# Exits and entries of two attentions in halves of tokens, another order at the causal entry, and a wait for each exponential tile

## The diff under test

The products still outstanding when the last group of B or C begins are done before that group's first transpose, so `C[0]` is complete. The exit of tokens 0 to 511 is then put between the tiles of the last group; tokens 512 to 1,023 follow after it. Norm, transposition and split of the next stage are done for each half, with the powers in more and smaller calls. At the causal entry the projections come in the order k = 0, 2, 1, and the first by halves, and so do the rotary products of VectorE. The first transposes of a group wait for the exponential of their own tile, not of all four. The matmuls of `keep_busy` become 4 + 6 for 16 at B's exit and 4 for 9 + 4 at C's.

```diff
-POWERS = [(2, 0), (1, 0), (2, 1), (1, 2), (1, 0), (1, 0)]
-SWIGLU_POWER, SEARCH_POWER, GELU_POWER = 1, 3, 4
+POWERS = [(0, 2, 0, 0, 4), (0, 1, 0, 4, 8), (1, 2, 0, 4, 8), (0, 1, 0, 0, 4), (0, 1, 0, 4, 8), (0, 2, 1, 0, 8), (0, 1, 2, 0, 8),
+          (0, 1, 0, 0, 8), (0, 1, 0, 0, 8)]
+SWIGLU_POWER, SEARCH_POWER, GELU_POWER = 4, 6, 7
...
+            if g == groups and a == 0 and flush:
+                steps += [("AV",) + t for t in waiting]
+                waiting.clear()
...
-            k, p = POWERS[n]
-            return nc.gpsimd.tensor_tensor(roots[:, 0:k], bases[:, 0:k], exponents[:, p:p + k], ALU.pow)
+            k0, k1_, p, c0, c1 = POWERS[n]
+            return nc.gpsimd.tensor_tensor(roots[:, k0:k1_, c0:c1], bases[:, k0:k1_, c0:c1],
+                                           exponents[:, p:p + k1_ - k0, c0:c1], ALU.pow)
...
-                        if j == 0:
-                            pe.wait_ge(self.s("probs"), 4 * x + 4)
                         self.wait_slot(pe, k)
                         for a in range(w // P, 4):
+                            if j == 0:
+                                pe.wait_ge(self.s("probs"), 4 * x + a + 1)
                             ins = nc.tensor.transpose(R[k % 2][:, chunk(a)], probs[:, x % 2, a, chunk(j)], ident[:])
                         ins.then_inc(self.s("turned"), 1)
+                        if tail and x == self.groups - 1:
+                            tail(j)
...
+                    def exit_spread(x, j):
+
+                        pe.wait_ge(sem(f"{x}_recip"), j + 1)
+                        pe.wait_ge(sem(f"{x}_context"), 2 * j + 1)
+                        for i in range(4):
+                            ins = nc.tensor.transpose(C[j][0:D, chunk(i)], exit_room(x)[:, (4 * j + i) * D:(4 * j + i + 1) * D], ident[:])
+                        ins.then_inc(sem(f"{x}_spread"), 1)
+
+                    def exit_out(x, j, w, k):
+
+                        pe.wait_ge(sem(f"{x}_context"), 2 * j + 2)
+                        for i in range(4):
+                            ins = mm(C[j][:, i * D:(i + 1) * D], fm2[0:k, chunk(4 * j + i)], w, start=True, stop=True)
+                        ins.then_inc(sem(f"{x}_out"), 1)
...
+                    def tail_b(j):
+
+                        if j == 3:
+                            exit_spread("B", 0)
+                        elif j == 5:
+                            pe.wait_ge(sem("padded"), 5)
+                            exit_out("B", 0, wout_b[:], D + 1)
+
                     AB.tensor(pe, scores_b, lambda x, j: v_pad[:, j, x // 2, :], fix_b, prepare_b,
-                              lambda: by_token(C[0], fm, wv_b[:], D + 1, D, sem("B_v")))
-                    normalise("B")
-                    pe.wait_ge(sem("B_context"), 2)
-                    pe.wait_ge(sem("padded"), 5)
-                    by_token(R[0], fm2, wout_b[:], D + 1, D, sem("B_out"))
-                    keep_busy(16)
-
-
-                    pe.wait_ge(sem("normalised"), 1)
-                    turn(xn, sem("x_turned"))
+                              lambda: by_token(C[0], fm, wv_b[:], D + 1, D, sem("B_v")), tail=tail_b)
+                    exit_spread("B", 1)
+                    exit_out("B", 1, wout_b[:], D + 1)
+                    keep_busy(4)
+                    turn_half(0, 1)
+                    keep_busy(6)
+                    turn_half(1, 2)
...
-                    pe.wait_ge(sem("C_rope"), 1)
-                    project_c(1, 0, [R[j][:] for j in range(2)])
-                    project_c(1, 1, [C[j][:] for j in range(2)])
-                    pe.wait_ge(sem("C_fm"), 2)
-                    project_c(0, 0, [S[0][:, half(j)] for j in range(2)])
-                    project_c(0, 1, [S[1][:, half(j)] for j in range(2)])
-                    pe.wait_ge(sem("C_rope"), 5)
+                    for j in range(2):
+                        pe.wait_ge(sem("C_rope"), j + 1)
+                        for x in range(2):
+                            mm(S[x][:, half(j)], c_lo[:, x, :], x_stack[:, half(j)], start=True, stop=False)
+                            mm(S[x][:, half(j)], qk_hi[:, 0, x, :], x_stack[:, half(j)], start=False, stop=True)\
+                                .then_inc(sem("C_proj"), 1)
+                    project_c(2, 0, [R[j][:] for j in range(2)])
+                    pe.wait_ge(sem("C_fm"), 4)
+                    project_c(2, 1, [C[j][:] for j in range(2)])
+                    pe.wait_ge(sem("C_rope"), 6)
+                    for x in range(2):
+                        project_c(1, x, [S[x][:, half(j)] for j in range(2)])
+                    pe.wait_ge(sem("C_rope"), 11)
                     by_token(C[0], fm, wv_c[:], D, 2 * DH, sem("C_v"))
...
-                    AC.tensor(pe, scores_c, lambda x, j: v_pad[:, j, x // 2, :])
-                    normalise("C")
-                    pe.wait_ge(sem("C_context"), 2)
-                    by_token(R[0], fm2, wo_c[:], D, D, sem("C_out"))
-                    keep_busy(9)
-
-
-                    pe.wait_ge(sem("normalised"), 2)
-                    turn(xn, sem("x_turned"))
...
+                    def tail_c(j):
+
+                        if j == 3:
+                            exit_spread("C", 0)
+                        elif j == 5:
+                            exit_out("C", 0, wo_c[:], D)
+
+                    AC.tensor(pe, scores_c, lambda x, j: v_pad[:, j, x // 2, :], tail=tail_c)
+                    exit_spread("C", 1)
+                    exit_out("C", 1, wo_c[:], D)
+                    turn_half(0, 3)
                     keep_busy(4)
-                    pe.wait_ge(sem("M_fm"), 2)
-                    by_token(R[0], fm, router[:], D, E, sem("M_logits"))
+                    turn_half(1, 4)
+                    for j in range(2):
+                        pe.wait_ge(sem("M_fm"), 2 * j + 1)
+                        for c in range(4 * j, 4 * j + 4):
+                            ins = mm(R[0][:, c * E:(c + 1) * E], fm[0:D, chunk(c)], router[:], start=True, stop=True)
+                        ins.then_inc(sem("M_logits"), 1)
...
+                    def context_half(x, j):
+                        att = {"B": AB, "C": AC}[x]
+                        act.wait_ge(sem(f"{x}_products"), att.t_until(att.groups - 2 + j))
+                        copy(context_sum[:, half(j)], C[j][D:P, :]).then_inc(sem(f"{x}_ctx_copied"), 1)
+
+                    softmax_of(AB, lambda n: T, tail=lambda j: context_half("B", 0) if j == 1 else None)
+                    context_half("B", 1)
...
+                    def exit_weights(x, j):
+                        att = {"B": AB, "C": AC}[x]
+                        dve.wait_ge(att.s("probs"), 4 * (att.groups - 1 + j))
+                        of_half = rsum[:].rearrange("p (h i) -> p h i", h=H)[:, :, 4 * j:4 * j + 4]
+                        step(v.reciprocal(of_half, of_half))
+                        by_chunk = rsum[:].rearrange("p (h i o) -> p i h o", h=H, o=1)[:, 4 * j:4 * j + 4]
+                        room = toks(sq[:]) if x == "B" else work[:]
+                        v.tensor_copy(room[:, 256 * j:256 * j + 256].rearrange("p (i h d) -> p i h d", i=4, h=H),
+                                      by_chunk.to_broadcast([P, 4, H, DH])).then_inc(sem(f"{x}_recip"), 1)
+
+                    def exit_sum(x, j):
+                        dve.wait_ge(sem(f"{x}_ctx_copied"), j + 1)
+                        v.tensor_tensor(context_sum[:, half(j)], C[j][0:D, :], context_sum[:, half(j)], ALU.add)\
+                            .then_inc(sem(f"{x}_context"), 1)
+
+                    def exit_scaled(x, j):
+                        dve.wait_ge(sem(f"{x}_spread"), j + 1)
+                        dve.wait_ge(sem(f"{x}_context"), 2 * j + 1)
+                        v.tensor_tensor(fm2[0:D, half(j)], context_sum[:, half(j)], C[j][0:D, :], ALU.mult)\
+                            .then_inc(sem(f"{x}_context"), 1)
...
+                            if x == 4 * AB.groups - 2:
+                                exit_weights("B", 0)
                         elif kind == "T":
                             AB.take_lo(dve, x, j)
-                    normalise("B")
-                    dve.wait_ge(sem("B_out"), 1)
+                            if x == AB.groups - 1:
+                                if j == 2:
+                                    exit_sum("B", 0)
+                                elif j == 4:
+                                    exit_weights("B", 1)
+                                    exit_scaled("B", 0)
+
+                    def into_causal(j):
+
+                        part = slice(4 * j, 4 * j + 4)
+                        dve.wait_ge(sem("B_out"), j + 1)
+                        step(v.tensor_tensor(h[:, part], C[j][:, 0:256].rearrange("p (c d) -> p c d", d=D), f_tok[:, part],
+                                             ALU.add))
+                        step(v.tensor_reduce(shift[:, part], h[:, part], X, ALU.add))
```

(149 more changed lines are left out.)

44 lines of the change are left out of this document (18 added, 26 removed).

## The program it belongs to

```python
# end of B; the residual follows
    attn = jax.nn.softmax(score, axis=-1)
    ctx = jnp.einsum('bhst,bthd->bshd', attn, v).reshape(B, S, D)
    return ctx @ Wout + bout
...
# start of C (its input is a layer norm of h)
    h = _rmsnorm(x, ln1_w)
    q = (h @ wq.T).reshape(Bx, Tx, NH, HD).transpose(0, 2, 1, 3)
    k = (h @ wk.T).reshape(Bx, Tx, NKV, HD).transpose(0, 2, 1, 3)
    v = (h @ wv.T).reshape(Bx, Tx, NKV, HD).transpose(0, 2, 1, 3)
...
    q = q * cos + _rotate_half(q) * sin
    k = k * cos + _rotate_half(k) * sin
...
# end of C, start of M
    x = x + y @ wo.T
    flat = _rmsnorm(x, ln2_w).reshape(-1, Cx)
    probs = jax.nn.softmax(flat @ router_w.T, axis=-1)
    tp, ti = jax.lax.top_k(probs, TOPK)
```

## The kernel as it stood

| | before |
|---|---|
| median of 3 runs | 2204.25 us (2202.81 to 2205.99) |
| the profiled execution | 2200.97 us, span 2199.2 us |
| busy TensorE / VectorE / ScalarE / GpSimd | 76% / 71% / 53% / 22% of the span |
| mean granted TensorE clock | 0.84 |

### One profiled run, no edit

How to read it: one execution, slowest core, us unless ns; L and a number is a source line. 1 busy time by engine, 2 the same in 40 slices (tenths; PEclk the granted TensorE clock), 3 DMA queues, 4 the chain that set the end, 5 groups by cost and what they waited for, 6 DMA issues and landing times. The chain is left out here.

```text
span 2199.2 us, 22761 instructions
## 1 busy us (share of the span) xinstructions
PE 1663.0 (76%) x7624; PEld 1200.0 (55%) x7624; DVE 1559.2 (71%) x2588; ACT 1172.8 (53%) x2042; POOL 489.8 (22%) x354
## 2 busy tenths in 40 slices
PE   4579877964869978884787988787387897877068
PEld 2368655633547856651555866564254785665044
DVE  5379676787468967769657977677756896766964
ACT  3147364475636627446563745555654572744646
POOL 5220001500640000421172000060145100023107
PEclk9779889886968979977887998997787798897578
DMA  7340200021042200003015020001103202001000
GB/s 279 100 101 11 87 1 6 20 82 44 6 103 56 80 15 1 5 20 115 10 33 125 12 89 1 6 20 58 68 0 88 74 12 85 1 0 58 0 11 5
DMA packets 33849, 103.59 MB, mean 47 GB/s; under 512 B 9114, under 2 KB 17628, under 8 KB 30253
## 3 DMA queue, kind: packets, MB, share of 16 engines
q1 hardware_dynamic: 32672, 99.07, 14.7%
q10 hardware_dynamic: 1053, 3.01, 0.4%
HBM read 67.27 MB, written 9.31 MB: 35 GB/s over the span
## 5 line engine op out<-in xcount | busy, mean ns | idle before, releaser
L829 DVE TENSOR_TENSOR probsT<-ring,probsT 128x512 fp32r<-128x512 f32 (+3 forms) x512 | 324.5, 638 | 117.1 <-ACT probsT L823 116.0
L823 ACT ACTIVATE probsT<-ring 128x512 fp32r<-128x512 f32 (+3 forms) x512 | 285.2, 557 | 208.1 <-PE ring L800 206.8
L800 PE MATMUL ring<-columns_sb,probs 128*128 128x128 f32 x1856 | 313.2, 291 | 81.0 <-ACT probs L1452 39.2
L943 POOL TENSOR_TENSOR probsT<-probs,probsT 128x512 fp32r<-128x512 f32 x224 | 291.0, 1299 | 185.1 <-ACT probsT L1293 168.3
L800 PEld LDWEIGHTS ring<-columns_sb,probs 128*128 128x128 f32 x1856 | 232.1, 149 | 168.1 <-DVE probsT L829 47.1
L1306 ACT ACTIVATE probs<-scores,nmax 128x1024 f32<-128x1024 f32 (+7 forms) x256 | 236.5, 924 | 69.2 <-DVE nmax L1533 69.2
L1533 DVE TENSOR_REDUCE nmax<-scores 128x1 f32<-128x1024 f32 (+7 forms) x256 | 252.4, 987 | 13.3 <-PE scores L1129 7.0
L501 POOL TENSOR_TENSOR st<-st,exponents 128x8 f32<-128x8 f32 (+1 forms) x24 | 49.5, 2062 | 844.2 <-DVE st L1527 686.4
L811 PE MATMUL context<-probsT,v_pad 128*128 128x512 f32 x448 | 202.8, 453 | 0.0
L1293 ACT ACTIVATE probsT<-probs 128x512 fp32r<-128x512 f32 x224 | 141.5, 632 | 88.8 <-PE context L1170 52.1
L814 PE MATMUL context<-probsT,v_pad 128*128 128x512 f32 x448 | 171.8, 384 | 0.7 <-DVE probsT L829 0.7
(11 more groups left out here) (373 smaller groups left out, 3630.5 us busy)
## 6 DMA issues: line engine op xcount, KB each, us to landing
region<-kept_m_hi SPq DMA_DIRECT2D x4, 2304.0 KB, 11.8
region<-kept_e_hi SPq DMA_DIRECT2D x4, 2048.0 KB, 9.3
region<-kept_m_lo SPq DMA_DIRECT2D x4, 1536.0 KB, 6.7
a_gate<-in_gateT SPq DMA_DIRECT2D x12, 512.0 KB, 3.5
halves<-in_gateT SPq DMA_DIRECT2D x12, 512.0 KB, 4.4
q_late<-q SPq DMA_DIRECT2D x16, 256.0 KB, 4.1
region<-kept_e_lo SPq DMA_DIRECT2D x4, 1024.0 KB, 4.8
region<-region SPq DMA_DIRECT2D x12, 256.0 KB, 4.5
```

Of the source, the lines that this page charges most:

```text
L800: ins = nc.tensor.transpose(R[k % 2][:, chunk(a)], probs[:, x % 2, a, chunk(j)], ident[:])
L823: nc.scalar.activation(probsT[:, 0, m % SPLIT, w:HALF], R[k % 2][:, w:HALF], ACT.Copy)\
L829: nc.vector.tensor_tensor(probsT[:, 1, m % SPLIT, w:HALF], R[k % 2][:, w:HALF], f(probsT[:, 0, m % SPLIT, w:HALF]), ALU.subtract).then_inc ...
L943: nc.gpsimd.tensor_tensor(probsT[:, 1, n % SPLIT, :], hidden[:, n % 3, :], f(probsT[:, 0, n % SPLIT, :]), ALU.subtract)\
```

## A guess before measuring

No engine was taken as full; short steps hopping between engines bound the path. Net 6.5, 3.8 and 2 us made 12.3 us a sequence, 49 us in all: 2155 us, raised to 2159 for costlier small operations, range 2140 to 2182.

## Measured

Faster: a run takes 1.1% less time than it did.

| | before | after |
|---|---|---|
| median | 2203.53 us (4 runs) | 2177.59 us (4 runs, 2177.43 to 2181.45) |
| ratio to the kernel before | | 0.9894, 95% interval 0.9882 to 0.9905 |
| span of the profiled execution | 2199.2 us | 2175.6 us |
| busy TensorE / VectorE / ScalarE / GpSimd | 76 / 71 / 53 / 22% | 76 / 72 / 54 / 23% |
| mean granted TensorE clock | 0.84 | 0.84 |

A forecast was written before the change was run, and what follows sets the result against it.

The forecast's parts named there:

- exits and entries: Exit of B to the causal scores, net 6.5 us a sequence, and exit of C to the router, net 3.8 us.
- the wait: Transposes waiting only for their own tile's exponential, in C and at B's last boundary: taken as 2 us a sequence.
- The direct part: At up to eight group boundaries of C, three of four transposes go ahead early: 0.35 us less each.
- VectorE was full as said: In B, where VectorE is full, the wait was said to gain only at the last boundary.
- From B's last remainder to the causal scores: Stretch to the first causal row maximum: 36.7 us becomes about 28 us by halves and new order.
- The exit of C to the router: Stretch behind C's last group: 16.1 us becomes about 10 us, with 2.2 us given back in the last group.
- The last groups: Work of half 0 between the last group's tiles lengthens B's by about 2.5 us, C's by 2.2 us.
- The net sums for the two exits: Shorter exits less longer last groups: 6.5 us a sequence for B, 3.8 us for C.
- The way to a slower kernel: 15 fewer fillers lower TensorE's clock from causal entry through C: some 15 us a sequence, about 2215 us; slower: 0.04.

## Review

### Why the prediction came out as it did

The kernel was forecast at 2159 us, range 2140 to 2182, and took 2177.59: faster, as said, and inside the range, but near its slow end. Of 12.3 us a sequence, 10.3 were expected from the exits and entries and 2 from the wait; the trace shows 2.4 from the exits and entries. Two errors of opposite sign cancelled in part, and it is partly luck that the time fell inside the range.

**The main cause of the measured gain is the wait for each tile's own exponential.** Put alone into the kernel before, it gave 2173.7 us, a ratio of 0.9871 (interval 0.9855 to 0.9888), where the whole change gave 0.9894. Taken out of the changed kernel, it left 2200.97 us, 0.9991 (0.9975 to 1.0007). So the halves of tokens, the weave of the first half (tokens 0 to 511) into the last group, and the new order of the causal entry together brought nothing measurable as they were written.

**The wait was said to bring 2 us a sequence; it brought 5.8 us with the rest of the change in place and 7.3 us alone.** The step that failed is the size. The direct part was right: ScalarE's idle time between the last exponential of a group and its first copy fell from 0.75 to 0.42 us, 0.33 us against the 0.35 us said, and all eight boundaries of C count, 2.6 us together. What was left out is gain where TensorE's granted clock was low. In C, with the wait alone, the clock was back at 1.00 some 8 us behind the first row maximum, where before it came back after 19 us, and the first groups gained another 2.2 us. In B, VectorE was full as said (12.62 us a group from the third to the seventh, before and after), but the first two groups gained 1.3 us, and there too the clock came back sooner. The Trainium skill, "TensorE: Matmul & The Clock Gate", Part 1, says that "the default state is throttled, and activity releases the throttle"; the trace agrees: before the change TensorE was busy 4.25 and 4.52 of 5 us in two windows at 0.50, and the granted clock then rose to 1.00. The early return in C is not the wait's alone: in the changed kernel with the wait taken out it came after 9 us too, and C's body took 59.97 us (61.60 before, 57.74 with the whole change). So of the 3.9 us that C's body gained, some 1.6 us come with the halves and the order, and 2.2 us with the wait.

**From B's last remainder to the causal scores the kernel was said to need 28 us in place of 36.7; it fell from 36.95 to 29.14 us on the mean.** The mechanism was right and nearly its size, though 1.1 us of it come with the wait (30.22 us without). What is missing is mostly a new wait of 2.54 us behind 16 filler matmuls, whose result nobody reads; with eight of them gone the stretch took 27.38 us and the kernel 2166.82 us. I had not asked whether fillers that fitted into the old entry fit into the shorter one.

**The exit of C to the router was said to fall by 6 us; it fell by 3.1 us, from 16.12 to 13.06.** Half the work was taken to need half the time. VectorE's 128x256 steps took 0.42 us against 0.69 us for 128x512. On TensorE the second half's projection of 8 matmul instructions took 1.96 us, as long as all 16 had taken (2.00 us): the granted clock there was low (0.76 on the mean over the first 5.5 us of the exit, against 0.83 over the first 10 us before, and 0.70 against 1.00 over the rest). In the last group, at a granted clock of 1.00, 8 took 1.10 us.

**The last groups were said to get longer by 2.5 us (B) and 2.2 us (C); they got longer by 4.4 and 4.1 us.** This is the dearest mistake, and a step was missing, not only a size. I added up the work that went in between the tiles, and not the order of TensorE's queue. Its two pieces for tokens 0 to 511, the spreading of the weights and the output projection, stood ahead of the next transposes and waited 1.19 and 1.68 us for VectorE. The ring, the two buffers that take the transposed blocks in turn, stood still behind them (ScalarE idle 2.10 and 3.11 us). With the same pieces two transposes later, and nothing else changed, the last groups took 12.91 and 10.01 us (before the change 12.24 and 9.16), and the kernel 2149.16 us, 0.9753 (0.9737 to 0.9769). So the place cost 28 us. With tokens 0 to 511 not woven in at all the kernel took 2175.33 us, no more than with the weave as it was: in the later place the weave is worth 26 us.

**The net sums for the two exits, 6.5 and 3.8 us a sequence, came out at 3.4 and -1.0 us**, by the stretches of the two traces (7.8 less 4.4, and 3.1 less 4.1). The first was also added up wrongly: 36.7 less 28 less 2.5 is 6.2, and four sequences of the difference are 1.2 us. Exits too hopeful and a wait too small hid each other in the total.

**The way to a slower kernel, fewer fillers and a low clock through C, did not come about.** Its price of 15 us a sequence was worked out from no row. The mean granted clock of C's body rose from 0.86 in all four sequences to 0.94 in three and 0.91 in one, and with eight more fillers gone the kernel was faster still.

What stays open: why the clock comes back sooner, with the wait as with the halves; and what the halves and the new order of the causal entry are worth each, for they were never run apart. Without the weave, both together with the wait gave 2175.33 us, no better than the wait alone (2173.70).

### What to carry to other kernels

A piece put between the steps of a ring must wait for nothing when the engine's queue reaches it: ask when its inputs are ready, not only how long it takes. Here the same work two transposed blocks later was worth 28 us. Where a step waits for a whole group, let its first parts wait for their own input only; here that alone was worth the whole measured gain. And when a chain gets shorter, measure the fillers in it again.

### What the runs showed of the hardware

The same instructions met different clocks in the four sequences of one execution: the 16 fillers ahead of C took 6.11, 6.46, 4.02 and 6.48 us in the four sequences of the changed kernel. The Trainium skill, "TensorE: Matmul & The Clock Gate", Part 1, says that the number of slow matmuls varies from run to run of one kernel; here it varies within one run. So a stretch of one sequence can mislead about an edit ahead of it; the mean of the four is the safer measure.

GpSimd's power took 2.93 us for 128x16, 1.64 to 1.67 us for 128x8 and 1.01 us for 128x4: by these three, near 0.16 us for each element of a partition and some 0.36 us besides, so cutting one in two costs about 0.36 us.
